# Second routed layer: rounds written out, evictions of query, key and value ahead of the copy of the routing rows

## What was changed

- `run_mains` writes all 8 rounds out with constant indices; the loop goes, on every engine.
- ScalarE evicts query, key and value first and copies the routing rows of round j+1 to SBUF after them (before: ahead of them).
- TensorE's wait for that copy (in the last round, for an addition to x) stands in `v_to_tokens`, ahead of the transposes into psM; before it stood ahead of the whole output mix.
- `scores` waits for query and key alone, and for the values from its third part on, which overwrites their PSUM buffer; before it waited for all three at its beginning.

```diff
--- before.py
+++ after.py
@@ -1743,13 +1743,8 @@
 
         def run_mains(eng, main):
 
-            main(0, 0)
-            main(1, 1)
-            with eng.Fori(1, ITERS // 2 - 1) as i:
-                main(2 * i, 0)
-                main(2 * i + 1, 1)
-            main(ITERS - 2, 0)
-            main(ITERS - 1, 1)
+            for j in range(ITERS):
+                main(j, j % 2)
 
         def is_first(j, n):
             return isinstance(j, int) and j < n
@@ -1848,12 +1843,12 @@
                             front_x(j + 1, 1 - q)
                         elif e == 12:
                             front_exp(j + 1)
-                        elif e == 15:
-                            front_parts(j + 1, 1 - q)
                 act.wait_ge(s("hidden").sem, s("hidden").at(qn(j, E)))
                 nc.scalar.activation(qkvT[:, 0, :], psQKV[0][:], ACT.Copy, scale=float(P) ** -0.5)
                 nc.scalar.activation(qkvT[:, 1, :], psQKV[1][:], ACT.Copy).then_inc(s("qkv_ready").sem, 1)
                 nc.scalar.activation(qkvT[:, 2, :], psQKV[2][:], ACT.Copy).then_inc(s("qkv_ready").sem, 1)
+                if not is_last(j):
+                    front_parts(j + 1, 1 - q)
                 for c in range(TPI):
                     nk = P * (c % 2 + 1)
                     act.wait_ge(s("maxed").sem, s("maxed").at(j * TPI + c + 1))
@@ -1911,15 +1906,21 @@
 
             def v_to_tokens(j):
                 pe.wait_ge(s("qkv_ready").sem, s("qkv_ready").at(2 * j + 2))
+                if is_last(j):
+                    pe.wait_ge(s("x_added").sem, s("x_added").at((j - 1) * TPI))
+                else:
+                    pe.wait_ge(s("gate_parts").sem, s("gate_parts").at(j + 2))
                 for c in range(TPI):
                     ins = nc.tensor.transpose(psM[:, c * P:(c + 1) * P], qkvT[:, 2, c * P:(c + 1) * P], ident[:])
                 ins.then_inc(s("vT").sem, 1)
 
             def scores(j):
-                pe.wait_ge(s("qkv_ready").sem, s("qkv_ready").at(2 * j + 2))
+                pe.wait_ge(s("qkv_ready").sem, s("qkv_ready").at(2 * j + 1))
                 for c in range(TPI):
                     t, b = c % 2, c // 2
                     nk = P * (t + 1)
+                    if c == 2:
+                        pe.wait_ge(s("qkv_ready").sem, s("qkv_ready").at(2 * j + 2))
                     nc.tensor.matmul(psA[c][:, 0:nk], qkvT[:, 0, c * P:(c + 1) * P], qkvT[:, 1, b * S:b * S + nk], start=True, stop=False)
                     nc.tensor.matmul(psA[c][:, t * P:nk], common["identb"][:], tri[:], start=False, stop=True).then_inc(s("scores").sem, 1)
 
@@ -1974,10 +1975,6 @@
                             if not is_first(j, 2):
                                 pe.wait_ge(s("x_added").sem, s("x_added").at((j - 1) * TPI))
                             front_parts(j + 1)
-                if is_last(j):
-                    pe.wait_ge(s("x_added").sem, s("x_added").at((j - 1) * TPI))
-                else:
-                    pe.wait_ge(s("gate_parts").sem, s("gate_parts").at(j + 2))
                 stages = {1: lambda: scores(j), 2: lambda: v_to_tokens(j), 5: lambda: (probs_T(j, 0), probs_T(j, 1)),
                           7: lambda: (probs_T(j, 2), probs_T(j, 3)), 9: lambda: attend(j)}
                 if is_first(j, 1):
```

## The program it belongs to

```python
def _L2_ffn_ref(hidden_states, sim_matrix, gates, q_proj, k_proj, v_proj, o_proj):
    ...
    rw = _gating(hidden_states, sim_matrix, gates).reshape(b, t, E)   # E = 16 routing weights per token
    q = jnp.einsum('btc,ech,bte->bth', hidden_states, q_proj, rw)
    k = jnp.einsum('btc,ech,bte->bth', hidden_states, k_proj, rw)
    v = jnp.einsum('btc,ech,bte->bth', hidden_states, v_proj, rw)
    scores = jnp.einsum('bqh,bkh->bqk', q, k) * scale
    scores = jnp.where(causal[None], scores, -jnp.inf)
    attn = jax.nn.softmax(scores, axis=-1)
    ao = jnp.einsum('bqk,bkh->bqh', attn, v)
    out = jnp.einsum('bth,ehc,bte->btc', ao, o_proj, rw)
    return out
...
x = x + _L2_ffn_ref(_layernorm(x, axis=-1), L2_ffn_sim_matrix, L2_ffn_gates, L2_ffn_q_proj, L2_ffn_k_proj, L2_ffn_v_proj, L2_ffn_o_proj)
```

## Baseline

| what | value |
| --- | --- |
| median of 3 runs | 1696.16 us (1691.3 to 1696.78) |
| profiled execution, its own time | 1700.22 us |
| its span in the profile | 1698.1 us |
| mean granted TensorE clock | 0.954 of full speed |
| TensorE matmul busy | 1495.5 us (88%), 8213 instructions |
| VectorE busy | 1203.1 us (71%), 2586 |
| ScalarE busy | 883.8 us (52%), 1622 |
| TensorE busy in the stretch 997 to 1055 us | 56.32 of 58 us |
| TensorE busy in the stretch 1112 to 1169 us | 54.06 of 57 us |

### One profiled run, no edit

How to read it: one execution, slowest core, us unless ns; L and a number is a source line. 1 busy time by engine, 2 the same in 40 slices (tenths; PEclk the granted TensorE clock), 3 DMA queues, 4 the chain that set the end, 5 groups by cost and what they waited for, 6 DMA issues and landing times. The chain is left out here.

```text
span 1698.1 us, 24919 instructions
## 1 busy us (share of the span) xinstructions
PE 1495.5 (88%) x8213; PEld 1049.1 (62%) x8213; DVE 1203.1 (71%) x2586; ACT 883.8 (52%) x1622; POOL 179.3 (11%) x172
## 2 busy tenths in 40 slices
PE   5999989898799999989979999999999989979307
PEld 5777775665466666566657867756766656645107
DVE  3889876697577676567757576767686558877895
ACT  2666644687366666566632332333333237847893
POOL 3111011112000000111510000000000011130000
PEclk9999999999799999999989999999999999989758
DMA  5000000321112112052202343343344312200001
GB/s 177 1 1 1 0 1 7 113 58 38 57 57 112 57 56 109 21 171 53 65 3 101 150 150 118 156 167 132 124 174 174 149 37 56 57 20 1 0 0 50
DMA packets 37902, 126.19 MB, mean 74 GB/s; under 512 B 10269, under 2 KB 13597, under 8 KB 26782
## 3 DMA queue, kind: packets, MB, share of 16 engines
q1 hardware_dynamic: 37790, 124.78, 21.1%
HBM read 103.38 MB, written 2.49 MB: 62 GB/s over the span
## 5 line engine op out<-in xcount | busy, mean ns | idle before, releaser
L1017 DVE TENSOR_REDUCE mP_a<-psY_a 128x8 f32<-128x512 f32 x192 | 125.5, 686 | 73.3 <-PE psY_a L843 73.1
L761 ACT ACTIVATE probs_a<-psX_a 128x512 f32<-128x512 f32 x192 | 112.7, 596 | 102.2 <-PE psX_a L870 101.2
L1843 ACT ACTIVATE xsh_f<-xs_f 128x512 fp32r<-128x512 f32 x128 | 79.9, 631 | 163.4 <-DVE xs_f L2086 163.3
L1948 PE MATMUL psX_f<-xs_f,wo_f2w 128*128 128x512 f32 x256 | 121.9, 608 | 6.8 <-ACT rwT_f L1832 4.7
L1595 DVE SCALAR_TENSOR_TENSOR g_f<-psU_f,cols_f1w,t_f 128x512 f32<-128x512 f32 (+1 forms) x104 | 78.0, 750 | 61.8 <-ACT t_f L1411 60.0
L870 PE MATMUL psX_a<-xs_a,ks_a 128*128 128x256 f32 x384 | 96.1, 332 | 10.1 <-ACT xs_a L750 10.1
L1411 ACT ACTIVATE t_f<-psU_f,cols_f1w 128x512 f32<-128x512 f32 (+1 forms) x104 | 71.2, 684 | 54.0 <-PE psU_f L1481 53.4
L1496 PE MATMUL psO_f<-h_f,w_f1w 128*128 128x512 f32 x192 | 98.4, 595 | 0.4 <-DVE h_f L1607 0.4
L1024 DVE RECIPROCAL heads_a<-psV_a 128x256 f32<-128x256 f32 x48 | 84.1, 1752 | 17.9 <-PE psV_a L883 17.9
L843 PE MATMUL psY_a<-ks_a,xs_a 96*128 96x256 f32 x384 | 91.8, 341 | 4.0 <-DMA xs_a<-ql_a 2.4
L2090 DVE TENSOR_TENSOR xsl_f<-xs_f,xsh_f 128x512 fp32r<-128x512 f32 x128 | 87.8, 686 | 7.7 <-ACT xsh_f L1843 6.2
(11 more groups left out here) (439 smaller groups left out, 3954.4 us busy)
## 6 DMA issues: line engine op xcount, KB each, us to landing
spread_f<-f_routes SPq DMA_DIRECT2D x16, 1024.0 KB, 5.5
wq_f2w<-f_routes SPq DMA_DIRECT2D x16, 1024.0 KB, 4.5
wk_f2w<-f_routes SPq DMA_DIRECT2D x16, 1024.0 KB, 4.6
wv_f2w<-f_routes SPq DMA_DIRECT2D x16, 1024.0 KB, 4.6
ring_f2w<-f_routes SPq DMA_DIRECT2D x16, 1024.0 KB, 4.7
xs_a<-qh_a SPq DMA_DIRECT2D x168, 64.0 KB, 2.0
xs_a<-ql_a SPq DMA_DIRECT2D x84, 64.0 KB, 2.0
xs_a<-probs_a SPq DMA_DIRECT2D x36, 64.0 KB, 2.0
```

Source lines behind the costliest of these rows:

```text
L761: nc.scalar.activation(probs[:, b % 2, g, :, :], psX[g % 2][:].rearrange("p (e t) -> p e t", e=2), ACT.Exp, scale=float(dv) ** -0.5).then_ ...
L1017: nc.vector.tensor_reduce(mP[:, b % 2, h // 2, col:col + 8], psY[h % 2][:].rearrange("p (h k) -> p h k", h=8), axis=AX.X, op=ALU.max).then ...
L1843: nc.scalar.activation(xsh[:, e % RING, :], xs[:, e % RING, :], ACT.Copy).then_inc(s("x_high").sem, 1)
L1948: nc.tensor.matmul(psX[:], wo[:, e, :], xs[:, e % RING, :], start=e == 0, stop=e == E - 1)\
```

## Expected

TensorE was taken to set the pace in the second routed layer; 7.4 us for its waits at the passages plus 4.0 us for the backward branch, 11.4 us off 1696.2, gave 1684.8, about 1685 us, range 1679 to 1691 us.

## Measured

The edit saved 1.0% of the run time.

The changed kernel takes 1676.41 us (median of 4 runs, 1671.48 to 1682.09) beside 1695.68 us (4 runs of the kernel before): 19.3 us less, ratio 0.9896, 95% interval 0.9866 to 0.9926. Timed a second time in more rounds it takes 1677.96 us (6 runs) beside 1693.47 us (11 runs): 15.5 us less, ratio 0.9906, interval 0.9886 to 0.9926. The forecast was 1685 us with a range from 1679 to 1691 us, a gain of 11.4 us.

A forecast was written before the change was run, and what follows sets the result against it.

The forecast's parts named there:

- two waits of TensorE: Second routed layer, passage to the output mix: waits for the routing-row copy and value eviction go, 4.7 + 0.7 + 1.5 + about 0.5, together 7.4 us.
- the backward branch of the loop: Between fourth and fifth round: writing out the rounds removes the gap and the lower-clock matmuls, 2.6 + 1.4 = 4.0 us.
- VectorE and the routes through memory: Ahead of the scores VectorE has idle time, the routes several microseconds of slack, so the gain should pass through whole.
- The way to the other side: Longer code brings an instruction-fetch gap in four newly written rounds, 16 us given back, about 1701 us; unlikely (slower: 0.02).

## Afterwards

### Why the forecast had the direction and the mechanism, and too small a gain

The forecast was 11.4 us: 7.4 us for two waits of TensorE at the passage from the query, key and value matmuls to the output mix, and 4.0 us for the backward branch of the loop. The measured gain is 15.5 to 19.3 us by the medians of two comparisons; the forecast's 11.4 us would be a ratio of 0.9933, above both intervals, which end at 0.9926. The rows of the layer give 14.3 us: 9.6 us at the passages and 4.7 us from the written-out rounds.

**The main cause of the gain** is that TensorE no longer stops at the passages, since ScalarE evicts query, key and value ahead of the copy of the routing rows and TensorE waits later for that copy: from the transposes of the routing weights to the scores it takes 1.34 us in each of six rounds, where it took 2.70 to 2.80 us. That both waits would go, but for 0.3 us in the last round, was forecast and came so: no wait for the routing rows is left, and of the 2.3 us for the evictions 0.3 us, in the last round. With the rounds written out alone the kernel took 1687.41 us beside 1692.92, with the loop kept and only the passages changed 1681.13 us beside the same: two thirds of the layer's gain lie at the passages.

**The step that failed** is the size of that term: 7.4 us were read off the idle times in the wait rows, and the passages are worth 9.6 us. (The time that the sum was taken off, 1696.2 us, failed besides: it was about 3 us too high, as told below.) A stop of TensorE costs more than its idle time, because matmuls that follow each other overlap in the rows. The account of round 1's passage shows it. Changed: the four transposes have a record of 0.60 us, but the mix matmul (a pair of passes) starts 0.44 us after their start; the pair has a record of 1.02 us, but the scores start 0.90 us after its start. Before, in the same places of the kernel:

```profile
995.73 0.60 PE L1902 MATMUL psM_f<-ident,ex_f 128*16 128x128 f32 x4
...
998.43 0.49 PE L1923 MATMUL psQ_f<-qkvT_f 128*128 128x128 f32 x2 [0.30 <-ACT qkvT_f L1856]
```

The transposes ran out to their end (0.60 in place of 0.44), TensorE stood 0.68 us, the pair ran 1.13 us to its end (in place of 0.90) and TensorE stood 0.30 us more: 0.16 + 0.68 + 0.23 + 0.30 = 1.37 us, of which the wait rows show 0.98. The other 0.39 us a passage are missing in them: about 0.27 us at the first stop (0.16 us, and 0.11 us because the pair after the stop has a record of 1.13 us and not 1.02) and 0.12 us at the second (1.02 - 0.90). The ends of matmuls are modelled in the profile, so this split is rough; the 1.36 us of the passage are measured from start to start and do not depend on it. The Trainium skill's page "TensorE: Matmul & The Clock Gate", section "Step-by-step: what each phase is for", says that the drain of one matmul overlaps the fill of the next. The trace agrees: 0.39 us for two stops here, and where only ScalarE's old order was put back into the changed kernel, leaving the second stop alone, the passage grew by 0.89 us with 0.77 us of idle time, again 0.12 us more.

Over the kernel the passages gave 0.95 us in round 0, 6 x 1.36 us, and 0.49 us in the last round, 9.6 us, where the forecast had 0.7, 6.2 and 0.5 us.

**That VectorE and the routes through memory would not take the gain back** held: from the scores to the next round's first matmul it takes 18.0 us in rounds 1 to 5 and 17.5 us in round 6 of the changed kernel, as with the rounds written out alone.

**The backward branch**, forecast as 2.6 us of gap and 1.4 us of lower clock, came as 2.54 and 1.47 us. (The forecast took TensorE's wait at the other changes between rounds as about 0.25 us; in the kernel before it is 0.83 us at the first and 0.20 to 0.35 us at the others.) The forecast missed about 0.7 us: the looped rounds were each some 0.1 us longer at the passage and again in their matmuls.

**The way to the other side**, that longer code would bring such a gap into each newly written round, did not come: at the changes between the newly written rounds TensorE waits 0.3 us, and nowhere between rounds of the changed kernel over 1.1 us, where the longest wait before was 2.84 us.

**What else took the time out of the range.** Even the right sum would have given 1696.2 - 14.3 = 1681.9 us, inside the range. The remainder is scatter. The 1696.2 us were the median of three runs, and the forecast took them as firm; over 21 and 11 further runs the kernel before took 1692.92 and 1693.47 us, with runs from 1686 to 1702. 1693 - 14.3 = 1679 us stands beside measured medians of 1676.41 and 1677.96 us.

The scatter goes with the granted clock. The 32 further runs of the kernel before go from 1700.5 us at a mean granted clock of 0.955 (two runs) to 1686.3 us at 0.963 (one run), and the 10 of the changed kernel from 1681.4 us at 0.956 (three runs) to 1672.9 us at 0.963 (two runs). At equal clocks the averages of the two kernels lie 13.4 to 16.4 us apart, beside the 14.3 us of the rows. The profile that the forecast was read from ran at 0.954. Its layer starts at 880.0 us, against 875.0 us in a second profile of the same kernel and 873.1 to 875.5 us in the five of kernels with the change or parts of it, though no instruction ahead of the layer was changed. Another 1.7 us lie in the last mix, which runs at a granted clock of 0.91 in some executions and 1.00 in others, with the change and without it. What makes the clock fall in one execution and not in another was not tried.

### What to carry to other kernels

Count what a stop of a pipelined engine costs from the starts of instructions on both sides (how much earlier could the next one begin), not from the idle time in the wait rows: here 1.36 us a round against 0.98. Two waits on one in-order queue are best taken away together: with TensorE's waits moved and ScalarE's old order kept, 4.2 of the 9.6 us came, as the first wait mostly turned into the second. And a change worth under one per cent wants a baseline of more than three runs before its range is drawn, with the granted clock of each run beside its time and the touched stretch compared apart from the rest.

### What the runs showed of the hardware that was not expected

- A stop of TensorE costs 0.12 to 0.27 us beyond the idle time in its row, by the lost overlap of neighbouring matmuls (0.39 us for two stops in a passage, 0.12 us for one).
- The backward branch of a loop whose body is two rounds leaves VectorE idle for 2.49 us (2.65 with the loop put back into the changed kernel), although the row's releaser, a matmul of the mix, does not explain it: in the changed kernel the same VectorE instruction starts 1.9 us before the mix ends, and in the looped one 0.7 us after. TensorE waits 2.83 to 3.00 us and then loses 1.3 to 1.6 us in matmuls at 1.2 GHz (granted clock 0.50 from 1132.6 to 1134.8 us before, and from 1122.1 to 1125.0 us with the loop put back). The gap stands in the three profiles with the loop and in none of the four without it. The Trainium skill's page "Advanced Engine Details and Errata", section "Control Flow Timing", puts a branch at about 51 ns and a compare-and-branch at about 108 ns; the gap here is over twenty times that, so it is not the branch instruction alone. Whether it is the fetch of instructions was not tried.
- The granted clock of one and the same stretch differs from execution to execution (0.91 and 1.00 in the last mix; 0.94 and 0.99 in 118 and 114 us of unchanged code ahead of the layer), and the time of a run goes with it: 1700.5 us at a mean of 0.955 and 1686.3 us at 0.963 for the same kernel.
